# Order of scores, turn and copies in an attention pipeline, and of an output projection's products

## What was changed

Three edits. TensorE issues both pairs of scores of unit u one after the other and then the turn of unit u - 2. ScalarE copies its half of the turned tiles of unit u - 2, not u - 1, behind the exponentials of unit u, and ahead of the copy of a finished row of heads. The output projection finishes one 128-wide output chunk (four products) before it starts the next, where it went through the four input chunks outermost.

```diff
-        OT_AT = (0, 1, 2, 3)
-        WO = [(k, c) for k in OT_AT for c in range(KD)]
...
                 for u in range(NU + 3):
                     if u < NU:
                         scores(u, 0)
+                        scores(u, 1)
                     if 2 <= u < NU + 2:
                         turn(u - 2)
-                    if u < NU:
-                        scores(u, 1)
                     if u >= 3:
                         weigh(u - 3)
...
-                for k, c in WO:
-                    if c == 0:
-                        pe.wait_ge(oT_d, b * KD + OT_AT.index(k) + 1)
-                    last = mmul(K[4 + c][:], wT[:, k, 5 * D + c * P:5 * D + (c + 1) * P], oT[:, k, :], start=k == OT_AT[0], stop=k == OT_AT[-1])
-                    if k == OT_AT[-1]:
-                        last.then_inc(x2_pe, 1)
+                for c in range(KD):
+                    for k in range(KD):
+                        if c == 0:
+                            pe.wait_ge(oT_d, b * KD + k + 1)
+                        last = mmul(K[4 + c][:], wT[:, k, 5 * D + c * P:5 * D + (c + 1) * P], oT[:, k, :], start=k == 0, stop=k == KD - 1)
+                    last.then_inc(x2_pe, 1)
...
                 for u in range(NU + 3):
                     if u < NU:
                         exps(u)
+                    if 2 <= u < NU + 2:
+                        pT(u - 2)
                     if u >= 3 and UNITS[u - 3][1] == 3:
                         heads(UNITS[u - 3][0])
-                    if 1 <= u <= NU:
-                        pT(u - 1)
...
-                for n, c in enumerate(OT_AT):
+                for c in range(KD):
```

## The program it belongs to

```python
x = x + attn(gru(cond, x))          # GRU over 512 steps, batch 4, width 512
x = x + moe(conv(x, cond))          # causal depthwise conv of 4 taps, then the FFN

def attn(x):                        # 8 heads, differential attention
    q, k, v = x @ wq.T, x @ wk.T, x @ wv.T
    scores = einsum("bhqd,bhkd->bhqk", q, k) / sqrt(dh)       # 16 half heads, dh = 64
    attn = softmax(scores + causal)
    attn = attn[:, :nh] - attn[:, nh:] * lmbda
    out = einsum("bhqk,bhkd->bhqd", attn, v)
    o = out * rsqrt(mean(out * out, per group) + EPS) * (1.0 - L_INIT)
    return o @ wo.T

def moe(x):                         # 32 experts, top 4, low-rank weights, one shared expert
    ...
```

## Baseline

| what | value |
|---|---|
| time, median of 3 runs | 3126.15 us (3125.58 to 3127.65) |
| profiled execution, its time and its span | 3122.21 us, 3120.5 us |
| PE busy | 2813.8 us (90%) |
| DVE busy | 1688.9 us (54%) |
| ACT busy | 1099.1 us (35%) |
| POOL busy | 629.2 us (20%) |
| granted TensorE clock, mean | 0.958 |
| granted clock 1860 to 1905 us, 2070 to 2090 us | 1.00, 0.50 |

### One profiled run, no edit

How to read it: one execution, slowest core, us unless ns; L and a number is a source line. 1 busy time by engine, 2 the same in 40 slices (tenths; PEclk the granted TensorE clock), 3 DMA queues, 4 the chain that set the end, 5 groups by cost and what they waited for, 6 DMA issues and landing times.

```text
span 3120.5 us, 141184 instructions
## 1 busy us (share of the span) xinstructions
PE 2813.8 (90%) x61760; PEld 2094.3 (67%) x61760; DVE 1688.9 (54%) x7242; ACT 1099.1 (35%) x4948; POOL 629.2 (20%) x2387
## 2 busy tenths in 40 slices
PE   8999999999999999999999998998978977599990
PEld 6888888888888888888887644444434443477770
DVE  4666666666666666666666525245253263622226
ACT  3433443444344334444343324133151251144330
POOL 2222222222222222222222100000000010156550
PEclk9999999999999999999999999989999998799995
DMA  3111111111111111111110000000000000388878
GB/s 132 45 34 45 44 36 40 39 43 32 41 42 35 39 39 43 32 41 41 37 34 29 28 1 1 34 1 1 34 1 21 14 1 7 125 314 316 296 257 319
DMA packets 75035, 211.85 MB, mean 68 GB/s; under 512 B 9522, under 2 KB 27986, under 8 KB 71890
## 3 DMA queue, kind: packets, MB, share of 16 engines
q1 hardware_dynamic: 58706, 157.05, 15.0%
q0 software_dynamic: 13440, 41.98, 3.9%
q10 hardware_dynamic: 2304, 4.20, 0.4%
HBM read 146.56 MB, written 56.62 MB: 65 GB/s over the span
## 4 chain that ended last, share of the span: by engine, by line
PE 45%; DVE 29%; ACT 11%; issue 7%; POOL 4%; DMA 4%; POOLq 0%; DVEq 0%; SPq 0%; ACTq 0%
PE banks L562 16%; PE banks L649 8%; DVE arena L1059 5%; ACT arena L868 3%; POOL arena L463 3%; ACT arena L875 3%; DVE arena L1067 3%; DVE arena L1081 3%; PE banks L680 3%; DVE arena L1063 3%; PE banks L821 3%; DVE arena L1070 2%; DVE arena L1074 2%; DVE arena L1068 2%; DMA y_d<-arena 2%
## 5 line engine op out<-in xcount | busy, mean ns | idle before, releaser
L562 PE MATMUL banks<-arena 128*4 128x128 f32 x49152 | 1533.3, 273 | 43.3 <-DVE arena L1072 6.3
L562 PEld LDWEIGHTS banks<-arena 128*4 128x4 f32 x49152 | 1223.6, 87 | 324.4 <-DVE arena L1081 184.8
L1059 DVE STREAM_TRANSPOSE arena<-banks 128x128 f32<-128x128 f32 x512 | 163.5, 319 | 383.1 <-PE banks L562 383.1
L868 ACT ACTIVATE arena<-arena 128x16 f32<-128x16 f32 x512 | 116.3, 227 | 707.5 <-DVE arena L1063 707.5
L568 PE MATMUL banks<-arena 128*32 128x128 f32 (+2 forms) x7208 | 331.9, 296 | 12.2 <-DMA arena<-wih_dram 7.9
L851 ACT ACTIVATE arena<-banks 128x512 f32<-128x512 f32 (+5 forms) x465 | 199.0, 434 | 352.7 <-PE banks L693 101.4
L649 PE MATMUL banks<-arena 128*128 128x512 f32 x640 | 279.0, 593 | 1.4 <-POOL arena L465 1.4
L461 POOL TENSOR_TENSOR arena<-arena 128x8 f32<-128x8 f32 x512 | 108.2, 211 | 629.4 <-ACT arena L868 626.6
L649 PEld LDWEIGHTS banks<-arena 128*128 128x128 f32 x640 | 120.8, 190 | 151.9 <-issue 151.9
L568 PEld LDWEIGHTS banks<-arena 128*32 128x32 f32 x7208 | 210.7, 111 | 14.2 <-issue 12.5
L465 POOL COPY arena<-arena 128x16 f32<-128x16 f32 x512 | 109.7, 214 | 393.6 <-DVE arena L1081 393.6
(11 more groups left out here) (200 smaller groups left out, 3413.8 us busy)
## 6 DMA issues: line engine op xcount, KB each, us to landing
arena<-comb_d SPq DMA_DIRECT2D x96, 640.0 KB, 6.6
arena<-y_d SPq DMA_DIRECT2D x16, 1024.0 KB, 7.6
arena<-experts_dram SPq DMA_DIRECT2D x64, 240.0 KB, 3.4
comb_d<-arena SPq DMA_DIRECT2D x64, 192.0 KB, 2.1
arena<-experts_dram SPq DMA_DIRECT2D x32, 320.0 KB, 3.8
comb_d<-arena SPq DMA_DIRECT2D x32, 256.0 KB, 2.4
arena<-attn_w_dram SPq DMA_DIRECT2D x24, 256.0 KB, 2.7
arena<-x_blocks_dram SPq DMA_DIRECT2D x16, 256.0 KB, 3.9
```

The source lines that it names most:

```text
L562: last = mmul(group(n, j), h[:, u % 2, k // 2, :, 1].rearrange("p (b q) -> p b q", q=2)[:, :, k % 2], grouped(whh[:, k, n * D:(n + 1) * D] ...
L868: av(sig1[:, :, 2], pre1, ACT.Sigmoid).then_inc(A_in, 1)
L1059: v.transpose(turned1[:].rearrange("p f b q -> p f q b"), in_chunks(K[0])).then_inc(turned_1, 1)
```

## Expected

TensorE's in-order stream was taken as the bound, so idle time removed there moves the end. Attention 32 us plus output projection 22 us gave 54 us off 3126: 3072 us, range 3045 to 3102.

## Measured

The kernel now needs 3.0% less time.

The changed kernel takes 3033.11 us (median of 4 runs, 3027.14 to 3041.19) against 3126.90 us of the kernel before beside it: ratio 0.9699 [0.9674, 0.9725], 94 us or 3% less. The profiled execution has a span of 3033.1 us, 87.4 us under that of before.

The account below looks back on a forecast made before the run.

Parts of the forecast that it names:

- The ring of the attention loop: Late attention unit: turn, second scores, second maximum, combine, VectorE's copy take 6.19 us; the new order takes the turn out.
- 32 us for the attention stage: Attention stage: gain taken from TensorE's 67.2 us wait before the transposes, 38 us by scaling, lowered to 32.
- The late unit: Late attention unit: VectorE's own work of 4.97 us becomes the limit, saving about 1.0 of 1.76 us idle.
- The small units: Small attention units: bound by latency more than by VectorE, so 38 us was taken as 32.
- What was scaled: Attention stage: the 57% idle saving of a late unit applied to all of the 67.2 us wait, 38 us.
- The clock: Attention stage: TensorE's clock falls to half in parts and could stay there longer, 40 us more at half clock.
- ScalarE's later copy: Attention loop: the copy is not awaited before the next second scores are through; no size given.
- The output projection: Behind each batch's attention: VectorE starts about 7.7 us sooner; 14.1 us of three batches and 7.7 of the last go, 22.
- The rival: Attention: turns behind second scores, 40 us more at half clock, gain cut to 10, time ends at 3132; slower 0.05.

## Afterwards

### Why the prediction was right in direction and wrong in size

The forecast was 3072 us, in a range of 3045 to 3102, with a gain of 54 us. The kernel takes 3033 us, 94 us less than before. The main cause of the outcome is the one that was forecast, but twice its size: with both edits of the attention loop and nothing else the kernel took 3065.2 us, ratio 0.980, and the attention stage of the profiled executions fell from 337.4 us to 274.4 us. The output projection alone gave 3100.3 us, ratio 0.992. The two gains, 63 and 28 us, add up to about the 94 us of the whole change.

**The ring of the attention loop.** The prediction said that the turn, the second scores, the second maximum, the combine and VectorE's copy formed a ring, and that issuing both scores ahead of the turn opens it. That was right. Before, a late unit went from turn to turn in 6.19 us with VectorE idle for 1.47 us before its second maximum; after, it takes 4.64 us with no wait of VectorE in it, and TensorE's wait in front of the turns fell from 67.2 to 11.1 us.

**The step that failed: 32 us for the attention stage, where 64.6 us went.** Four things were wrong in that term.

1. The late unit. VectorE was named as the next limit, rightly, at 4.97 us; measured were 4.64 us, since its instructions start closer than the sum of the separate pieces says: the two maxima of 1.23 us each took 2.35 us together. By the prediction's own numbers 6.19 less 4.97 was 1.22 us, and it wrote 1.0 of 1.76. Measured: 1.55 us.
2. The small units. The prediction took 38 us down to 32, from no row, because units with few keys would be bound by latency. Measured in the first batch, from turn to turn: four intervals around the units of 256 keys took 16.1 us in all before and 12.9 after (20% less), the next four, around 384 keys, 20.5 and 15.9 (23% less), and the two late ones 12.0 and 9.0 (25% less). The first three, around 128 keys, gained less, 11.2 and 10.0 (11%). At 256 keys VectorE's wait ahead of its second maximum fell from about 1.1 us to 0.2 us. So the ring holds from 256 keys on, and the discount was too large.
3. What was scaled. The share was applied to one wait of 67.2 us. TensorE's idle time in the stage was 74.9 us and fell by 47.5, which is more than the 38 us before the discount.
4. The clock. TensorE's busy time in the stage fell by 17.1 us for the same products. The prediction counted only idle time, and named the clock only as a danger. The granted clock stood at half in about 92 us of the stage before and about 61 us after; half of those 31 us, some 15 us, is about what the busy time shows.

The same stage of six kernels shows what this fall goes with (the last two columns are estimates, added up in steps of 1 us):

| kernel | TensorE busy, us | at half clock, us | of that in the last 25 us of a batch's stage |
|---|---|---|---|
| before | 262.5 | 92 | 31 |
| ScalarE's later copies alone | 264.2 | 99 | 31 |
| output projection alone | 271.0 | 116 | 24 |
| TensorE's order alone | 245.1 | 68 | 0 |
| both edits of the loop | 246.6 | 65 | 14 |
| the whole change | 245.4 | 61 | 10 |

So the fall of the busy time comes with TensorE's order: all three kernels with the new order lie under all three with the old one. Its size is less sure than its sign, because kernels with the old loop differ by 8.5 us among themselves. Earlier in the stage the two orders overlap (61 to 92 us with the old one, 51 to 68 with the new one); in the last 25 us they do not. The end of the first batch is one example, from the third last turn with the second scores that go with it to the group sums, before and then with TensorE's order alone (busy us of PE, PEld, DVE, ACT, POOL; clock third from the end):

```profile
1910.90:1930.20 19.30, 16.11 (x102) 10.96 (x103) 8.19 (x14) 5.17 (x12) 1.01 (x3) 0.73 0.00 1
```

```profile
1914.20:1929.30 15.10, 11.90 (x105) 8.01 (x104) 8.55 (x14) 5.55 (x13) 1.43 (x3) 1.00 0.00 1
```

TensorE's work is the same (the few instructions apart are missing records) and its idle time is 3.2 us in both, yet the second takes 4.2 us less, all of it busy time, at a clock of 1.00 instead of 0.73. Equal idle time at different clocks also says that the amount of idle time alone does not set the clock here. Before, the stretch from 1860 to 1905 us, with TensorE busy for 73% of it, ran at 1.00. Why one stretch of the loop fell and another did not stays open.

**ScalarE's later copy.** The prediction said that it is not awaited before the next second scores are through, and gave it no part in the gain. The first was right: no wait of a turn for it shows in the changed kernel. The second was a gap: with TensorE's order changed and the early copy kept, the kernel took 3104.6 us, only 24 us less, because ScalarE then holds the next exponentials back until the turn is done, and the turn stands behind the second scores, which wait for exponentials. TensorE's idle time hardly fell, 74.9 to 68.0 us; the wait moved from the turn to the scores (53.7 us). With the late copy alone nothing changed: 3125.2 us, ratio 0.9992. So TensorE's order removes one ring and makes another, and the late copy opens that one. The two alone give 24 us and nothing that can be measured; together they give 63 us (3128.5 to 3065.2).

**The output projection.** The prediction said that VectorE would start 7.7 us sooner and 22 us would go: 14.1 us in three batches and 7.7 in the last. Measured: VectorE started 7.73 us sooner in the first batch, and 19.6 us went between the projection's start and the router products. The mechanism and the last batch held. In each of the first three batches 3.9 of 4.68 us went, as 0.78 us of waiting for ScalarE's copy of a projection appeared behind it.

**The router products, not in the sum.** They took 6.7 us less in all, with no change to them. With the projection changed alone, in the old attention loop, they ran 7.8 to 7.9 us at a clock of 1.00 in the three batches where the wait ahead of them had gone, and 10.4 us at 0.75 in the last, where 3.8 us of it remained. With the attention loop changed alone they stayed at 9.5 to 10.6 us. So the wait cost its own time and then part of the speed of what followed. Before, in the first batch, with the wait of 4.68 us from 1966.4 to 1971.0, the clock was 1.00 ahead of it, 0.50 right behind it, and 1.00 again in the later router products:

```profile
1963.00:1966.00 3.00, 3.00 (x8) 1.14 (x6) 2.86 (x6) 0.55 (x1) 0.00 (x0) 1.00 0.00 0
1971.00:1975.00 4.00, 3.97 (x8) 2.86 (x9) 0.00 (x0) 0.00 (x0) 0.00 (x0) 0.50 0.00 0
1977.00:1981.00 4.00, 4.00 (x18) 3.12 (x17) 0.00 (x0) 0.94 (x4) 0.00 (x0) 1.00 0.00 0
```

The Trainium skill, "TensorE: Matmul & The Clock Gate", section "What's actually happening", states that the throttled clock is the default and that activity of the array releases it. These three rows agree with it.

**The rival.** More time at half clock, because the turn moved back, was the strongest case against. The opposite happened: half clock fell from about 92 to 61 us of the stage.

The sum of the stages: 64.6 of attention, 19.6 of the projection, 6.7 of the router, less 3.5 in the rest of the span, are the 87.4 us between the two spans. Of the 3.5 us 2.1 lie ahead of attention's first scores, where the six kernels are the same and still differ: these scores start between 1845.9 and 1850.7 us.

### What to carry to other kernels

When one engine's order is changed to open a ring of waits, write down the next ring through every engine's own instruction order before pricing it: here TensorE's new order was worth 24 us with ScalarE's old order and 63 us with the new one, while ScalarE's new order alone was worth nothing. Price the new limit for small units as for large ones, as start to start distances rather than a sum of durations. Where TensorE waits, allow for the speed of its next products too: here about a quarter of the gain (17.1 and 6.7 us of the 87.4 between the profiled executions) came as shorter products at a higher granted clock, not as less idle time. Take the clock's part from several kernels if they are there, as it varied by 8.5 us between kernels with one and the same loop.

### What the hardware showed

A wait of 4.7 to 11.5 us ahead of dense products was followed by a clock of 0.72 to 0.83 over the next 9.4 to 10.9 us, in all sixteen cases of the four kernels with the old projection; a wait of about 0.8 us was followed by 1.00 in all six cases, three in the full change and three in the projection alone; a wait of 3.8 us was followed by 0.73 and 0.75. In the last batch, where no projections of a next batch fill the wait, TensorE also idles 4.00 us ahead of the products that spread the group norms, and the output projection behind it took 16.95 us in the changed kernel for the same 32 instructions that took 14.00 us in the other batches. That a reordering would lower TensorE's busy time by 17 us, more than it lowered idle time (6.9 us, with TensorE's order alone), was not expected. What sets the clock inside the attention loop, where waits are under 3 us each, stays open: the clock was never varied apart from the order of the work.
